# A third one-hot per super on ScalarE in layer 1 of a graph network, and a ring of five for the others

### What is the reference?

```python
# layer 1 (the arguments y, ex are the node features after layer 0 and the edge features)
feat = jnp.concatenate([y[src], ex], axis=1)          # 100000 x 48
m = jax.nn.relu(feat @ W1.T + b1)                      # 48 hidden values per edge
s = jax.ops.segment_sum(m, dst, num_segments=n_nodes)
cnt = jax.ops.segment_sum(jnp.ones((m.shape[0],), m.dtype), dst, num_segments=n_nodes)
z = jnp.where(cnt[:, None] > 0, s / jnp.maximum(cnt, 1.0)[:, None], 0.0)
h = jax.nn.relu(z @ W2.T + b2)
...
x = _layernorm(x + h, axis=-1)
```

### What was edited?

One-hot numbers 4, 8 and 12 are made by ScalarE instead of 6 and 12. VectorE makes ten instead of 11, into a ring of five buffers instead of six, so the number of one-hot buffers stays at eight. VectorE clears the unwanted half of the super before (`clear_half`) after its fifth one-hot, since that place goes by the ring's size. ScalarE's order gets a third `distance` and `end`, and the second `end` moves ahead of the second ReLU of the picked super before.

```diff
-        ACT_PICKS = (6, 12)
+        ACT_PICKS = (4, 8, 12)
         VECTOR_PICKS = [h for h in range(HALF_TILES) if h not in ACT_PICKS]
-        RING = 6
+        RING = 5
...
                     end(s, 0)
+                    distance(s, slot, 1)
                     if not first_use(s):
                         relu(PICKED, s - 1, 0)
+                    end(s, 1)
+                    if not first_use(s):
                         relu(PICKED, s - 1, 1)
                         copy_sent(LOOKED_UP, s - 1)
-                    distance(s, slot, 1)
+                    distance(s, slot, 2)
                     if not first_use(s):
                         copy_turned(PICKED, s - 1)
+                    end(s, 2)
                     relu(LOOKED_UP, s, 0)
-                    end(s, 1)
                     relu(LOOKED_UP, s, 1)
                     if not first_use(s):
                         copy_sent(PICKED, s - 1)
```

### Where does the old version spend its time?

The page is one execution under the profiler, slowest core; times in us unless marked ns, Lnnn a source line. Parts: engine busy times, 40 slices in busy tenths (PEclk is TensorE's granted clock), DMA queues, the critical chain, the costliest instruction groups (busy, mean ns, idle before and its releaser), DMA issues. The chain is left out here.

```text
span 2065.4 us, 45175 instructions
## 1 busy us (share of the span) xinstructions
PE 1874.1 (91%) x12850; PEld 1397.8 (68%) x12851; DVE 1688.8 (82%) x1936; ACT 1296.9 (63%) x1885; POOL 768.8 (37%) x517
## 2 busy tenths in 40 slices
PE   0899999999998999999999995999999999999774
PEld 0455555555555999999999994666666666666674
DVE  4799999999998999999999984777777777677695
ACT  1444444444445999999999982666666666666662
POOL 0334444433331000000000004888888888888100
PEclk9999999999998999999999996999999999999655
DMA  5333333333331000000000003444444443444000
GB/s 157 112 108 112 112 112 110 112 112 107 111 109 31 1 0 0 0 0 0 0 0 0 0 0 73 95 93 94 95 95 95 94 94 91 95 95 95 3 0 9
DMA packets 116964, 135.34 MB, mean 66 GB/s; under 512 B 43663, under 2 KB 101527, under 8 KB 116934
## 3 DMA queue, kind: packets, MB, share of 16 engines
q1 hardware_dynamic: 96400, 123.40, 21.7%
q0 software_dynamic: 19200, 10.07, 3.5%
q10 hardware_dynamic: 1334, 1.51, 0.2%
HBM read 115.82 MB, written 18.63 MB: 65 GB/s over the span
## 5 line engine op out<-in xcount | busy, mean ns | idle before, releaser
L883 PE MATMUL src_sums_ps<-src_place,src_masked 125*128 125x400 f32 x3200 | 582.6, 344 | 5.7 <-DVE src_place L844 5.7
L883 PEld LDWEIGHTS src_sums_ps<-src_place,src_masked 125*128 125x128 f32 x3200 | 582.2, 189 | 6.5 <-DVE src_masked L837 6.4
L1150 DVE TENSOR_SCALAR pick_m<-index_m,node_id 128x1000 fp32r<-128x1000 int16 x550 | 424.9, 824 | 186.5 <-PE gather_ps_m L1283 174.5
L1129 POOL DMA_INDIRECT node_rows_m<-hidden_table,src_id_m x400 | 527.0, 1317 | 121.8 <-issue 116.3
L501 DVE TENSOR_TENSOR outer_m<-bond_ps_m,x_sb_m 128x1000 f32<-128x1000 f32 x400 | 470.3, 1197 | 55.6 <-PE turned_ps_m L600 46.2
L1283 PE MATMUL gather_ps_m<-pick_m,pair_parts 128*128 128x500 f32 x1300 | 392.2, 418 | 9.6 <-DVE pick_m L1150 9.6
L687 POOL TENSOR_TENSOR bond_m<-bond_whole_m,bond_m 64x1000 fp32r<-64x1000 f32 x100 | 233.2, 2332 | 350.1 <-ACT bond_m L548 350.1
L805 ACT ACTIVATE src_place<-node_iota,src_quarter_col 125x800 fp32r<-125x800 int16 x300 | 287.8, 960 | 54.3 <-PE src_sums_ps L883 54.1
L844 DVE TENSOR_SCALAR src_place<-node_iota,src_quarter_col 125x800 fp32r<-125x800 int16 x500 | 298.9, 631 | 10.6 <-PE src_sums_ps L883 3.3
L1283 PEld LDWEIGHTS gather_ps_m<-pick_m,pair_parts 128*128 128x128 f32 x1300 | 225.5, 192 | 97.1 <-issue 42.0
L644 PE MATMUL bond_ps_m<-bond_m,spread_bond_sb 128*128 128x500 f32 x800 | 274.4, 425 | 2.6 <-POOL bond_m L687 2.4
(11 more groups left out here) (136 smaller groups left out, 1714.9 us busy)
## 6 DMA issues: line engine op xcount, KB each, us to landing
index_m<-row_table SPq DMA_DIRECT2D x150, 250.0 KB, 3.3
gathered_m<-window_table SPq DMA_DIRECT2D x200, 64.0 KB, 1.8
bond_whole_m<-bond_rows SPq DMA_DIRECT2D x200, 62.5 KB, 2.4
bond_parts_dram<-bond_m SPq DMA_DIRECT2D x100, 125.0 KB, 3.0
bond_m<-bond_parts_dram SPq DMA_DIRECT2D x100, 125.0 KB
bond_m<-bond_parts_dram SPq DMA_DIRECT2D x200, 62.5 KB
mask_m<-half_table SPq DMA_DIRECT2D x100, 125.0 KB, 2.8
node_rows_m<-hidden_table,src_id_m POOLq DMA_INDIRECT x400
```

The lines of the kernel that those rows point to most:

```text
L883: last = nc.tensor.matmul(sums_ps[:, a, b, 0:HALF_QUARTER], masked[:, slot, t, 2 * a:2 * a + 2, :].rearrange("p q c -> p (q c)"), place[:, ...
L1129: pool.indirect_dma_start(node_rows[:, slot, t, :], None, hidden_table, bass.IndirectOffsetOnAxis(src_id[:, at:at + 1], 0)).then_inc(rows_ ...
L1150: nc.vector.tensor_scalar(pick[:, pick_slot(h), :], index[:, slot, :], node_id[:, h:h + 1], None, ALU.is_equal).then_inc(pick_ready, 1)
```

### How long did it take before?

| what | before |
|---|---|
| median of three runs | 2067.26 us |
| the profiled execution's own time | 2067.22 us |
| span of the profile | 2065.4 us |
| busy TensorE matmul / weight load | 1874.1 / 1397.8 us |
| busy VectorE | 1688.8 us |
| busy ScalarE | 1296.9 us |
| busy GpSimd | 768.8 us |
| GpSimd, 400 indirect DMAs of line 1129 | 527.0 us |
| GpSimd, idle before these | 121.8 us, of it 116.3 put down to "issue" |

### What did the forecast say?

GpSimd's indirect DMAs and their issue gaps were taken to bound the hidden stage; the steady part summed to 0 and the tail to a few tenths either way, giving 2067.0 us, range 2063.5 to 2071.0 us.

### Faster or slower?

The kernel needs nearly the same time, 0.49% more.

The change made the kernel slower: 2076.69 us median against 2066.64 us before (six runs each), a ratio of 1.0049 with a 95% interval of 1.0035 to 1.0062. That is 10 us, and above the range that the prediction gave.

What follows compares the result with a forecast made beforehand.

Steps and rivals of the forecast that it cites:

- GpSimd sets the pace of the hidden stage: Steady part, 1300 to 1900 us: GpSimd's DMAs (488.4 us) and gaps add up to 601.1 us, so it never waits.
- the sum for the steady part: Hidden stage's steady part: one-hot moves and delayed ReLUs all lie off GpSimd's path, so the change adds 0.
- one-hots taken from VectorE: Hidden stage: VectorE loses one one-hot of 0.82 us a pair, but already idles 3.5 us a pair; worth 0.
- The rival that the prediction named: ScalarE's longer order delays TensorE 1.35 us in 48 pairs: 65 us, about 2132 us; slower by over 0.2%: chance 0.09.
- the stage's tail: Some 12 us of the hidden stage after the last rows land: the new order may cost or give a few tenths.

### Why was the prediction wrong?

The prediction was no change, 2067.0 us; the kernel took 2076.69 us, 0.49% more than before. Main cause: with a ring of five VectorE makes more of its one-hots singly, as TensorE frees buffers, and one-hots that start at odd moments hold up GpSimd's indirect DMAs (the fetches), which set the pace of the hidden stage. The 400 fetches grew from 527.0 to 535.6 us. With one more wait on VectorE, which makes the ten one-hots of a super come in one run (back to back), they fell to 507.8 us and the kernel to 2049.35 us; with the ring of six back, and the rest of the change kept, they took 525.4 us and the kernel 2066.5 us. With VectorE's one-hots cut to 16 of 1000 columns they took 486.4 us.

- Right: GpSimd sets the pace of the hidden stage. Its fetches and their gaps fill the stretch from 1300 to 1900 us before and after (601.1 and 602.3 us, fetches cut by the edges counted whole), and TensorE waits for the rows in both (36.9 and 38.6 us).
- Wrong, and the step that failed: "None of this is on GpSimd's path, so the sum for the steady part is 0." The prediction took the mean fetch of 1.32 us as fixed and concluded from the waits that GpSimd waits for nobody. A wait inside an instruction is not listed as a wait; it is in the instruction's duration. The rows to look at were in the trace of the kernel before: fetches between 1.21 and 1.70 us for the same work. With VectorE's one-hots cut to 16 of 1000 columns a fetch took 1.21 us; so before the change the 400 fetches of 1.32 us already held 40.6 us of hold-ups. The term was put at 0 and measured 8.6 us.
- Wrong in the same way: one-hots taken from VectorE were held to be worth nothing, since it idles 3.5 us a pair. Its idle time is indeed worth nothing, but when it works matters. Ten one-hots a super, in 196 runs over the stage, cost the fetches 535.6 us; eleven, in 146 runs, 527.0 us.
- The rival that the prediction named, ScalarE's longer order holding TensorE back, did not happen: the kernel before with a third, unread one-hot on ScalarE in the new order took 2067.8 us, 0.9995 of before (0.9986 to 1.0005).
- Right: the stage's tail was put at a few tenths at most. From the last fetch to the next stage it is 13.8 us before and after.

What remains open is why long runs cost the fetches less than single one-hots. The rows fit this account: in the kernel with the added wait, five one-hots of a run took 3.84 us, so two take 1.54 us, close to the 1.55 us of a fetch with its gap (1.25 + 0.30). Inside a run the two engines do keep step there: in 135 of the 400 fetches one-hots start about 0.10 us and 0.74 us into the fetch, and such a fetch takes 1.25 us on average; after the change only 30 are placed so. That the fetch gets past in the break between two one-hots, and that the near equality of the two lengths keeps the step, is argued and not shown, for no run changed one of these lengths alone. That long runs shorten the fetches is shown. Nor was it tried which part of a fetch's work has to get past VectorE.

### What carries over to other kernels?

Where GpSimd's indirect DMAs set the pace, look at the spread of one instruction's duration, not only at its waits: 1.21 to 1.70 us for the same work is a hold-up from outside, here from VectorE's one-hots. An engine off the critical path can be given waits, so that it works in a few long runs; here one such wait was worth 27 us, against 1.6 us of fetches for the one-hot that left VectorE. Before a ring is made smaller, count how many instructions its owner will start singly: over these kernels a start of a run went with some 0.2 us of fetch time on average.

### What was not expected of the hardware?

- A one-hot of VectorE (128 x 1000, int16 to fp32r) and an indirect DMA of GpSimd hold each other up: the fetch goes from 1.21 to as much as 1.71 us, the one-hot from 0.74 to 0.98 us and more. After the change a run's first one-hot takes 0.74 us if it starts in the first 0.5 us of a fetch, and 1.05 us on average if it starts 0.6 to 0.7 us in (7 cases).
- They do so only at certain points: a one-hot starting 0.01 us into a fetch left both at full speed (0.74 and 1.21 us), one starting 0.51 us into it made it 1.59 us long, ending 0.34 us after the one-hot.
- Adding a wait to an engine off the path made the whole kernel 1.3% faster (2076.69 to 2049.35 us), and 0.9% faster than the kernel before it was changed.
